# Attention pass of a graph network: SyncE loads the side rows in five pieces instead of one transfer

## The edit

In pass "d" the side rows of a tile are loaded by five transfers of 160 KB, one for each s, that count 16 each on the same semaphore. The first goes out where the whole load did. The other four follow the store of the running rows: s = 1 waits for the first step's side rows of tile t to have been used (`side_done`, which is `d_q`), s = 2 for the second's, s = 3 and s = 4 for the third's. VectorE waits for the larger count (`sides_d`). Passes "b" and "c" and the stores are as they were.

```diff
+        def sides_d(t, tp):
+            return 16 * tiles_of(tp) + t * (8 * SUB) + (16 * SUB if tp == 0 else 8 * SUB)
+
...
+                def load_chain(t, tp, s):
+                    sp.dma_start(edge0[tp][:, s].rearrange("p k f -> p (k f)"),
+                                 chains(starts_d)[:, s, bass.ds(t * (KS * F), KS * F)]).then_inc(e_in[tp], 16)
+
...
-                    if with_side:
+                    if c == "b":
                         sp.wait_ge(side_done, t * KS)
                         load(t + 1, 1 - tp)
+                    if c == "d":
+                        sp.wait_ge(side_done, t * KS)
+                        load_chain(t + 1, 1 - tp, 0)
                     sp.wait_ge(run_done, t * KS)
                     store(t - 1, 1 - tp)
-
-                if with_side:
+                    if c == "d":
+                        for s in range(1, SUB):
+                            sp.wait_ge(side_done, t * KS + min(s, KS - 2))
+                            load_chain(t + 1, 1 - tp, s)
+
+                if c == "b":
                     load(0, 0)
                     load(1, 1)
+                if c == "d":
+                    for tp in range(2):
+                        for s in range(SUB):
+                            load_chain(tp, tp, s)
...
-                v.wait_ge(e_in[tp], sides(1, t, tp))
+                v.wait_ge(e_in[tp], sides_d(t, tp))
```

## What the kernel has to compute

```python
ke, qe, ve = (k[src], q[dst], v[src])
kw = typed_head_linear(ke, rel_att, etype)
qw = typed_head_linear(qe, rel_att, etype)
a = (kw * qw).sum(-1) * rel_pri[:, etype].T / sqrt_d
m = typed_head_linear(ve, rel_msg, etype)
amax = jax.ops.segment_max(a, dst, num_segments=n)
ex = jnp.exp(a - amax[dst])
denom = jax.ops.segment_sum(ex, dst, num_segments=n)
alpha = ex / denom[dst]
h = jax.ops.segment_sum(m * alpha[:, :, None], dst, num_segments=n)
```

## Where the time went without the edit

| | before |
|---|---|
| median of 3 runs | 16966.68 us (16963.35 to 16972.3) |
| the profiled execution, its own time | 16971.28 us |
| its span in the profile | 16969.5 us |
| busy: GpSimd (POOL) | 12643.5 us, 75% |
| busy: VectorE (DVE) | 7162.4 us, 42% |
| busy: TensorE (PE) | 4696.1 us, 28% |
| gathers of the attention pass | first at 12761.9 us, last at 16769.1 us |

### One profiled run, no edit

The page is one execution under the profiler, slowest core; times in us unless marked ns, Lnnn a source line. Parts: engine busy times, 40 slices in busy tenths (PEclk is TensorE's granted clock), DMA queues, the critical chain, the costliest instruction groups (busy, mean ns, idle before and its releaser), DMA issues.

```text
span 16969.5 us, 125997 instructions
## 1 busy us (share of the span) xinstructions
PE 4696.1 (28%) x20680; PEld 3692.8 (22%) x20680; DVE 7162.4 (42%) x16418; ACT 950.6 (6%) x4299; POOL 12643.5 (75%) x13050
## 2 busy tenths in 40 slices
PE   3222222221677777877700000000050000000002
PEld 2111111110577777777500000000030000000001
DVE  6544555444344444444511111111144444444445
ACT  0000000000000000000100000000020000000000
POOL 5777777777777777777677777777777777777776
PEclk7555555555555555555555555555575555555555
DMA  3322222222344444444222222222243333333332
GB/s 81 87 76 76 79 78 76 76 76 65 96 108 111 108 108 111 108 108 111 73 49 53 51 53 51 53 51 53 51 149 113 105 106 104 105 106 107 105 105 74
DMA packets 1464892, 1467.48 MB, mean 86 GB/s; under 512 B 727295, under 2 KB 1226454, under 8 KB 1464697
## 3 DMA queue, kind: packets, MB, share of 16 engines
q1 hardware_dynamic: 1029864, 830.47, 16.2%
q0 software_dynamic: 416960, 533.81, 13.4%
q10 hardware_dynamic: 18000, 102.41, 1.5%
HBM read 863.05 MB, written 602.69 MB: 86 GB/s over the span
## 4 chain that ended last, share of the span: by engine, by line
POOL 31%; issue 20%; DMA 13%; PE 6%; DVE 5%; POOLq 0%; ACT 0%; DVEq 0%; SPq 0%; ACTq 0%
POOL gat L646 29%; DMA gat<-tab_t,gi 8%; DMA gat<-tab_b,gi 4%; PE pair L1013 2%; DVE ar L1731 1%; PE bank L1002 1%; DVE run_sb L1708 1%; PE bank L990 1%; PE bank L1004 1%; POOL r L663 1%; DVE ub L1458 1%; POOL start_rows L615 1%; PE pair L1119 0%; DVE wm L1695 0%; DVE ta L1702 0%
## 5 line engine op out<-in xcount | busy, mean ns | idle before, releaser
L603 POOL DMA_INDIRECT perm<-at,ag_idx x3125 | 3087.4, 988 | 1085.9 <-issue 951.9
L646 POOL DMA_INDIRECT gat<-tab_t,gi x3125 | 2988.7, 956 | 1019.6 <-issue 800.7
L646 POOL DMA_INDIRECT gat<-tab_b,gi x3125 | 3025.8, 968 | 952.1 <-issue 898.2
L646 POOL DMA_INDIRECT gat<-tab_x,gi x3125 | 2986.0, 956 | 1000.7 <-issue 1000.1
L1034 PE MATMUL pair<-ident,tails 128*64 128x128 f32 (+1 forms) x20 | 4.9, 421 | 7985.0 <-DVE tails L1483 4031.0
L1013 PE MATMUL pair<-blk,ohb 128*128 128x65 f32 x7500 | 1762.9, 422 | 0.2 <-DVE ohb L1425 0.2
L1034 PEld LDWEIGHTS pair<-ident,tails 128*64 128x64 f32 (+1 forms) x20 | 3.1, 169 | 7986.7 <-DVE tails L1483 4031.8
L1593 DVE TENSOR_TENSOR run_sb<-p,gat 128x320 f32<-128x320 f32 x625 | 317.2, 508 | 3282.5 <-DMA gat<-tab_x,gi 3282.5
L1013 PEld LDWEIGHTS pair<-blk,ohb 128*128 128x128 f32 x7500 | 1645.1, 329 | 74.0 <-DVE ohb L1425 0.7
L1299 DVE TENSOR_TENSOR oh_s<-iota_bf,st_sh 128x490 bf16<-128x490 bf16 x625 | 417.5, 668 | 1709.0 <-DMA perm<-at,ag_idx 1706.8
L1724 DVE TENSOR_TENSOR pr<-gat,cur 128x320 f32<-128x320 f32 x625 | 307.9, 493 | 1824.5 <-DMA gat<-tab_t,gi 1807.1
(11 more groups left out here) (298 smaller groups left out, 9439.7 us busy)
## 6 DMA issues: line engine op xcount, KB each, us to landing
edge<-start_rows SPq DMA_DIRECT2D x250, 800.0 KB
run<-run_sb SPq DMA_DIRECT2D x250, 800.0 KB, 4.1
blk<-perm SPq DMA_DIRECT2D x750, 165.0 KB, 2.4
run<-run_sb SPq DMA_DIRECT2D x125, 900.0 KB, 4.4
at<-in_edge_attr SPq DMA_DIRECT2D x625, 160.0 KB, 4.8
start_rows<-zeros ACTq DMA_DIRECT2D x125, 800.0 KB, 4.4
tab_t<-trow SPq DMA_DIRECT2D x98, 512.0 KB
perm<-at,ag_idx POOLq DMA_INDIRECT x3125
```

The costliest lines, as they stand in the source:

```text
L603: pool.indirect_dma_start(perm_d, rows(perm_d, ag_idx[tp][:, k, s:s + 1]), at[tp][:, s, k, :], None).then_inc(a_sc[tp], 16)
L646: pool.indirect_dma_start(gat[:, k, s, 0:width], None, table, rows(table, gi[tp][:, s, k:k + 1])).then_inc(g_in[k], 16)
```

## On the chip

Run time stayed within half a per cent, up by 0.39%.

The changed kernel is slower: 17031.09 us (median of 8 runs, 17025.2 to 17034.6) against 16963.76 us, a ratio of 1.0039 with a 95% interval of 1.0028 to 1.005. The prediction had been 16910 us, faster.

A forecast was written before the change was run, and what follows sets the result against it. GpSimd's gathers were taken to set the attention pass's pace. From 16967 us, 70 us went for the side load's stall and 12 us came back for pieces behind the store: about 16910 us, range 16885 to 16968.

The forecast's parts named there:

- GpSimd sets the pace: Attention pass: undisturbed gathers start 1.25 us apart, so 25 make 31.25 us; a tile takes about 31.9 us.
- The whole load costs 0.6 us a tile: Side load: product 2.6 us late, some 2 us hidden, 0.6 us paid 125 times; removing that stall gives -70 us.
- one piece in its place hides: Piece 0 in the load's place: product about 0.5 us late, inside the hidden 2 us, so the stall goes.
- Two pieces behind the store add 1.0 us of lateness: Pieces 1 and 2 behind the run store: about 1.0 us of lateness, taken as 0.1 us a tile, +12 us.
- the 1.1 us that are left: Behind the store: L1708, ending at 15474.66, had about 1.1 us left before it would hold a gather.
- The stall could merely move to the store: Rival: store and pieces exceed the 1.1 us, stall moves there, about 16965 us; within 0.2% had chance 0.26.
- the 0.26 given to no change: Whole kernel: chance 0.26 that the time stays within 0.2% of the kernel before.
- Nothing was put in for the gathers' own duration: Attention pass gathers: the sum held only -70 us for the stall and +12 us for the pieces.

## Review

### Why the prediction was wrong

The change took 16963.76 to 17031.09 us; 16910 had been predicted. The main cause: it removed the stall of GpSimd behind the side load but put an almost equal one behind the store of the running rows, where two of the five pieces (1 and 2) go out, and with the new order GpSimd's gathers are held longer by VectorE. In the attention pass the stall (GpSimd's idle time beyond its usual 0.305 us a gather) went from 67 to 57 us, and the time in which gathers were held (beyond 0.945 us each) from 36 to 107 us; together +61 us, the length that the pass gained. With pieces 1 and 2 sent out 8 us later and pieces 3 and 4 4 us later, so that none is near the store, the kernel took 16945.23 us. That undoes the stall (57 to 0 us) and part of the holding (107 to 88 us).

1. *GpSimd sets the pace, 31.25 us a tile plus what it waits.* Right, but for what its gathers are held (point 5). In the changed kernel and six variants of it the time moved against the kernel before by what the gathers' busy and idle time moved, within 9 us.
2. *The whole load costs 0.6 us a tile, and one piece in its place hides.* Right. The old stall came to 0.54 us a tile; the gather behind the first piece starts with its usual 0.30 us, and the product there (VectorE's multiplication of the gathered keys with the queries) is 0.24 us late.
3. *Two pieces behind the store add 1.0 us of lateness, in proportion to bytes, inside the 1.1 us that are left: 0.1 us a tile, 12 us.* This term failed, on both sides. The pieces made the product 1.2 us later than in the kernel with no piece near the store (4.13 instead of 2.97 us after the last gather), 1.4 us later than in the kernel before. And with the old stall gone only 0.76 us was left on average, not 1.1, which was read from one tile (before the change it was about 0.9). So GpSimd stalled 0.46 us in each tile: 57 us instead of 12. Nor do bytes alone decide such a lateness. Gathered rows did not share the engines with SyncE's transfer, they stood still: none of their packets moved in 2 us behind the store. What counts is how long an unbroken run of SyncE's bytes is, and where it falls: the whole load and the store silenced the gathers for 2.5 us each, but the load's silence began 0.3 us after the end of the step's last gather and made the product 2.6 us late, the store's began 1.1 us before that gather's end and made it 1.1 us late. The same bytes cut in pieces 0.5 us apart let rows through: with all five pieces back to back in the old place the product was 0.8 us late instead of 2.6 and the kernel took 16913.85 us; with the store cut in five too, and the pieces still behind it, 16944.55 us.
4. *The stall could merely move to the store, and the time then stays at 16965 us.* This rival, inside the 0.26 given to no change, named what the stall did; its time was 66 us too low, for the most part for the reason of point 5.
5. *Nothing was put in for the gathers' own duration.* This was the larger miss, 71 us. A gather takes 0.945 us unless one of some VectorE operations lies across its start or its end. The stall behind the store lets a gather begin 0.80 us after the end of the accumulation into the running rows (L1708), and there the cur update, which puts new queries in place, begins 0.07 us before that: in nearly every tile that gather took 1.24 us and the next 1.05 us on average, 0.4 us together. Behind the old stall VectorE began the cur update 0.22 us or more after the gather (0.43 us on average), and the gather was not held. With the cur update put behind ScalarE's exponentials in that one step the kernel took 16989.23 us, 42 us less than the changed kernel. Of the other holding, 0.22 us a tile is at the third gather of the first step, which ends inside L1708, where the first piece makes VectorE's chain 0.24 us late. That one was read from the trace and not tried by itself.

The Trainium skill (SBUF — State Buffer, "Who interferes with whom") says that VectorE and GpSimd share a pair of SBUF ports, that VectorE contends for it in its 2-port modes, or with two SBUF inputs against a GpSimd instruction that reads SBUF, and that the one that issues first gets it and the other is blocked. It does not name the cur update's instruction. For this one the traces agree in part: about 110 gathers of the kernel before that began 0.05 us or less before it kept 0.94 us, while 161 gathers of the changed kernel that began 0.05 to 0.1 us after it took 1.24 us; but a cur update that began behind a gather still took its usual 0.52 us, it was not blocked. The same section of the Trainium skill says that a reduction never contends on this chip; here all 113 gathers of the changed kernel whose usual end fell more than 0.1 us behind the start of the reduction (L1749, L1731 of before) and before its end ended with it, so the measurement decides. In the kernel before only 4 fell there, and ended with it too; 96 had their usual end in the first 0.1 us of the reduction, and 86 of them were not held. The Trainium skill (DMA: Bandwidth & Descriptors, "Queues, rings and completion order") has each DMA engine take turns between its queues; no turn of the gathers can be seen in the 2 us behind the store.

What stays open: why L1708, the decay product (L1702) and the reduction hold a gather at its end while the other two products (L1695, L1724) never do; what keeps gathered rows from moving while a long transfer of SyncE's is under way; and whether the 0.22 us at the first step would go, were piece 0 smaller or gone.

### What to carry to other kernels

A transfer is not hidden or paid by its bytes alone: where indirect gathers feed the critical chain, ask how long an unbroken run of other bytes shuts them out and whether that falls on the rows waited for, and cut it, in place, before moving it: here the load cut in place gave 16913.85 us, cut with four pieces moved behind the store 17031.09 us. Read the room that is left from many tiles, and after the stall that the change removes. When a stall is moved, look at what the restarted engine then meets; here the same 0.5 us of stall cost another 0.4 us at its new place, because it started GpSimd in step with a VectorE operation. And read the mean duration beside the idle time: the idle time fell by 11 us while the kernel became 67 us slower.

### What the runs showed of the hardware

- While a transfer from SyncE's queue filled the engines, gathers moved no packet: queue q1 at 102.6% of 16 engines and q0 absent in 2 us, 2.5 us on average behind the 800 KB load and behind the 900 KB store; with 160 KB or 180 KB pieces issued 0.5 us apart, q0 had 19.1% of 3 us in both cases.
- Five transfers of 160 KB took SyncE 2.4 us to issue, 0.33 us each with a pitch of 0.52 us; one of 800 KB took 0.56 us.
- A gather whose usual end (0.945 us after its start) falls more than 0.1 us behind the start of an L1708, and before its end, ends with it: 364 of 364 in 115 tiles before the change, 0.09 us late on average, up to 0.33 us. The reduction and the decay product do the same (113 of 113 after the change, 68 of 68 before). None of 383 gathers across L1695 was held.
- A gather that begins 0.05 to 0.1 us after a cur update ends 0.79 us after the update's end, 0.29 us late on average (161 of 161 in 115 tiles after the change). With a memset started together with the gather and the cur update 0.14 us behind, it was 0.44 us late.
